# Four-layer network on eight cores: layer 3's head and tail in another order, one barrier fewer after layers 1 to 3, four fills instead of eight at the end of layer 2

## The chip, the cores and the metric

One Trainium2 chip, one program on all 8 cores. Each core takes one batch entry of 512 tokens by 128 features and no core sends anything to another. The metric is the device time in microseconds of the slowest core, over repeated runs of the same program.

## What is computed

The reference is a chain of four layers on `x` (512 tokens, 128 features). Each layer normalises `x` and adds the results of two branches to it:

```python
xn = layernorm(x); x = x + L0_attn(xn) + L0_ffn(xn)   # attention, local attention
xn = layernorm(x); x = x + L1_attn(xn) + L1_ffn(xn)   # long convolution, soft mixture of experts
xn = layernorm(x); x = x + L2_attn(xn) + L2_ffn(xn)   # gated memory, FP4 linear layers
xn = layernorm(x); x = x + L3_attn(xn) + L3_ffn(xn)   # two state-space scans, top-1 mixture
```

The change lies mostly in layer 3. Its first branch normalises `xn` again and runs a selective scan forwards (direction `f`) and backwards (direction `b`), 256 inner channels and 16 states each:

```python
def mamba(x):                                # once per direction, with weights of its own
    xp, z = split(x @ W_in.T)                # 2 x 256 channels
    xc = silu(causal_conv4(xp) + b_conv)
    dt, B, C = split(xc @ W_x.T)             # 8, 16, 16 rows
    dt = softplus(dt @ W_dt.T + b_dt)
    h[t] = h[t-1] * exp(dt * A) + dt * xc * B;  y = sum_n(h * C) + xc * D
    return (y * silu(z)) @ W_out.T
x + 0.5 * (mamba_f(xn) + flip(mamba_b(flip(xn))))
```

The second branch picks one of 8 experts for each token and adds `gelu(xn @ W1 + b1) @ W2 + b2` of that expert.

## The kernel before, in words

Features lie on the 128 partitions and the 512 tokens along the free dimension, so that `x`, `xn` and `h` are tiles of 128 by 512 in float32. A layer is a `Stage`: it allocates its tiles and semaphores, opens a block with one instruction list for each engine, and closes it. The block's end is a barrier of all five engines. Then `Stage.__exit__` (lines 121 to 129) lets SyncE clear the stage's semaphores (line 127) and puts a second barrier behind it (line 128), so that the next layer may be given the same semaphores.

Within a layer there is no scheduler: each engine's list is written out by hand, and where two branches share an engine, `take_turns` deals their steps out alternately.

`fill` (lines 186 to 193, matmuls at line 192) issues bf16 matmuls of 128 by 512 whose result nobody reads. They stand where TensorE would have nothing to do. Layer 2 ends with 8 of them, behind its last real matmul (`layer2`, line 1995).

Layer 3, head (`tensor_project`, `scalar_project`, `vector_project`). PSUM is one tile of eight banks. `tensor_in(i, half)` (line 2087) makes two banks: half 0 is `xp` of direction i (banks 0, 1 for `f`, 4, 5 for `b`), half 1 is `z` (banks 2, 3 and 6, 7). ScalarE copies `xp` out (line 2210), VectorE does the four taps of the convolution from it (lines 2263 and 2265), ScalarE applies Silu to the convolution (`scalar_x`, line 2189) and to `z` (`scalar_z`, line 2196). `tensor_x` (line 2100) makes the rows for dt, B and C in the first bank of the direction, from which ScalarE takes the dt rows (`scalar_xdt`, line 2201) and VectorE the B and C rows; `split` (lines 2281 to 2288, seven steps, each of which needs the one before) cuts these into three bf16 parts. `tensor_dt` (line 2115) and a Softplus on ScalarE (line 2222) make dt. VectorE's list is: convolution `f`, convolution `b`, `split(0)`, `split(1)`, `inputs(0)` (line 2294), then the loop. The expert branch's masks come in between: TensorE transposes the choice (line 2442), ScalarE copies it out (lines 2500 to 2503), TensorE spreads it over 8 masks through banks 2, 3, 6 and 7 (line 2449), and ScalarE copies each out (line 2506).

Layer 3, loop: 32 units, 16 states in each direction. For each, TensorE spreads the B row (line 2150), VectorE multiplies (line 2317) and runs two scans (line 2327), GpSimd multiplies both halves by the C row (lines 2365 and 2370) and sums channel half 0 (line 2377), TensorE sums channel half 1 in bank 7 through the identity (line 2171). The experts' matmuls (lines 2477 and 2487) and Gelus are dealt in between. `s_norm_cen` holds in this part of the layer the chosen expert's result (`sel`), which VectorE fills by masks (line 2549).

Layer 3, tail. After the last unit's scans VectorE does the last product of half 1 itself (line 2333), then two products with `z` (`gate`, line 2304), TensorE the last two output matmuls (line 2182), and VectorE adds half of bank 0 to `x` (line 2339). GpSimd has added `sel` to `x` (line 2559) ahead of its own last unit. Then come the block's barrier, the clearing, the second barrier, and the DMA of the result (line 2648).

## Time and profile before

| what | us |
|---|---|
| median of 3 runs | 673.65 |
| lowest and highest of them | 667.45 and 687.94 |
| the profiled execution's own time | 667.74 |
| its span, on the slowest core (core 6) | 665.9 |
| spans of the eight cores | 659.3 to 665.9 |

The span runs from a core's first to its last instruction; 1.8 us of the profiled execution's time lie outside it. "PEclk", or the granted clock, is the share of TensorE's full 2.4 GHz that it was given: 1.00 is 2.4 GHz, 0.50 is 1.2 GHz. A float32 matmul of 512 columns shows as two records.

### The profile page before, as it was taken

The numbers are of one execution on the slowest core, as the hardware profiler recorded it, in microseconds if no ns is written. First come the engines' busy times: TensorE is split into PE (matmuls) and PEld (weight loads), VectorE is DVE, ScalarE is ACT, GpSimd is POOL, SyncE is SP. The second block draws the span as 40 slices with busy tenths as digits, with TensorE's granted clock in tenths as the row PEclk, the third lists the DMA queues.
The fourth block names the chain that finished last, engine by engine and source line by source line (L and its number), as shares of the span: only waits on it lengthen the run. The fifth ranks groups of instructions, "written<-read, shape, count | busy, mean of one in ns | idle before, by whom it ended". The sixth has DMA issues, their size and how long they took to land. (4 is left out here: it accounts for less than half of the span.)

```text
span 665.9 us, 7071 instructions; the slowest of 8 cores (659.3 to 665.9 us)
## 1 busy us (share of the span) xinstructions
PE 575.0 (86%) x1887; PEld 260.8 (39%) x1887; DVE 487.8 (73%) x980; ACT 340.3 (51%) x715; POOL 275.9 (41%) x268
## 2 busy tenths in 40 slices
PE   5878788898987988779999998998989889797985
PEld 2444343333543443344444544334552234232431
DVE  3798887657868788456778562695737799999994
ACT  0446688574567797323241212645615878646510
POOL 0472235333973454200000000331121499999994
PEclk9897697868986799897999999999997789989987
DMA  8950002221122124150131100000040246444330
GB/s 236 359 189 0 1 0 49 47 49 40 38 58 49 32 41 81 32 176 1 48 94 48 47 1 0 0 1 0 1 126 0 68 62 100 92 126 69 73 49 16
DMA packets 43271, 41.66 MB, mean 63 GB/s; under 512 B 35776, under 2 KB 36032, under 8 KB 42592
## 3 DMA queue, kind: packets, MB, share of 16 engines
q1 hardware_dynamic: 43232, 41.21, 25.4%
q8 instruction: 16, 0.26, 0.2%
q14 instruction: 23, 0.19, 0.1%
HBM read 32.48 MB, written 0.33 MB: 49 GB/s over the span
## 5 line engine op out<-in xcount | busy, mean ns | idle before, releaser
L2327 DVE TENSOR_TENSOR_SCAN s_ss_st<-s_ss_da,s_banks 128x512 f32<-128x512 f32 x64 | 74.5, 1205 | 0.8
L563 POOL TENSOR_SCALAR s_exps<-s_exps,s_inv 128x512 bf16<-128x512 bf16 x64 | 45.1, 712 | 59.4 <-DVE s_inv L633 59.4
L875 POOL TENSOR_TENSOR s_loc_work<-s_loc_work,s_loc_tot 128x384 f32<-128x384 f32 x32 | 27.9, 872 | 51.4 <-DVE s_loc_tot L1009 51.4
L616 DVE TENSOR_SCALAR_CACHE_REDUCE s_scores<-s_att_s 128x512 bf16<-128x512 f32 x64 | 43.5, 680 | 5.6 <-PE s_att_s L508 5.5
L284 POOL TENSOR_TENSOR s_sc_n_rstd<-s_sc_n_var,held_pack 128x4 f32<-128x4 f32 x3 | 3.0, 1007 | 99.8 <-DVE s_sc_n_var L278 99.8
L539 ACT ACTIVATE s_exps<-s_scores 128x512 bf16<-128x512 bf16 x64 | 39.8, 622 | 6.8 <-DVE s_scores L619 6.4
L2365 POOL TENSOR_TENSOR s_ss_hc<-s_ss_st,s_ss_cs 128x512 f32<-128x512 f32 x32 | 41.0, 1281 | 5.0 <-DVE s_ss_st L2327 4.6
L2487 PE MATMUL s_banks<-s_hid,s_experts 128*128 128x512 f32 x64 | 33.6, 651 | 8.6 <-DVE s_norm_cen L2549 8.6
L1412 DVE TENSOR_TENSOR s_hid<-s_gate,s_u_ps 128x512 f32<-128x512 f32 x32 | 22.0, 686 | 25.1 <-PE s_u_ps L1331 22.1
L549 ACT ACTIVATE s_junk_act<-s_exps 128x512 bf16<-128x512 bf16 x64 | 39.6, 618 | 0.1
L2370 POOL TENSOR_TENSOR s_ss_hc<-s_ss_st,s_ss_cs 128x512 f32<-128x512 f32 x31 | 39.4, 1271 | 0.0
L2171 PE MATMUL s_banks<-s_ss_hc,held_pack 128*128 128x512 f32 x64 | 36.3, 650 | 3.0 <-DVE s_ss_hc L2333 1.9
L1358 ACT ACTIVATE s_gate<-s_g_ps 128x512 f32<-128x512 f32 x32 | 18.4, 595 | 37.1 <-PE s_g_ps L1297 33.6
L2477 PE MATMUL s_banks<-xn,s_experts 128*128 128x512 f32 x64 | 34.4, 662 | 2.3 <-ACT s_hid L2519 2.3
L1331 PE MATMUL s_u_ps<-s_weighted_x,s_experts 128*128 128x512 f32 x64 | 34.4, 621 | 0.8 <-DVE s_weighted_x L1405 0.8
L2519 ACT ACTIVATE s_hid<-s_banks,held_pack 128x512 f32<-128x512 f32 x32 | 21.9, 687 | 25.2 <-PE s_banks L2477 25.1
L1297 PE MATMUL s_g_ps<-xn,s_experts 128*128 128x512 f32 x64 | 33.6, 609 | 0.0
L508 PE MATMUL s_att_s<-s_att_k,s_att_q 64*128 64x512 bf16 x64 | 25.9, 420 | 7.8 <-DVE s_scores L616 4.5
L865 POOL TENSOR_TENSOR s_loc_rn<-s_loc_ss,held_pack 128x8 f32<-128x8 f32 x16 | 27.6, 1725 | 11.9 <-DVE s_loc_ss L960 11.9
L531 ACT ACTIVATE s_rot<-s_att_s 128x512 bf16<-128x512 f32 x32 | 17.4, 596 | 28.7 <-PE s_att_s L469 26.8
L795 PE MATMUL s_loc_bank<-s_loc_k,s_loc_q 64*128 64x192 f32 x128 | 24.9, 434 | 6.9 <-DVE s_loc_work L1001 6.1
L1001 DVE SCALAR_TENSOR_TENSOR s_loc_work<-s_loc_bank,s_loc_rn,held_pack_early 128x192 f32<-128x192 f32 x64 | 23.4, 407 | 8.5 <-PE s_loc_bank L795 8.4
(478 smaller groups left out, 1376.4 us busy)
## 6 DMA issues: line engine op xcount, KB each, us to landing
s_ss_cs<-held_c SPq DMA_DIRECT2D x32, 256.0 KB, 4.4
s_experts<-in_moe SPq DMA_DIRECT2D x8, 768.0 KB, 5.1
held_pack<-in_pack SPq DMA_DIRECT2D x1, 4947.5 KB, 39.9
s_experts<-in_moe SPq DMA_DIRECT2D x8, 512.0 KB, 6.3
held_pack_early<-in_pack_early SPq DMA_DIRECT2D x1, 3050.0 KB, 26.5
held_pack_early<-in_pack_early SPq DMA_DIRECT2D x1, 1357.0 KB, 9.1
held_packb<-in_packb SPq DMA_DIRECT2D x1, 1320.2 KB, 14.6
held_pack_early<-in_pack_early SPq DMA_DIRECT2D x1, 1024.0 KB, 17.2
```

Of the source, the lines that this page charges most:

```text
L539: act.activation(self.ex[:, u % self.EXPS, :], self.sc[:, u % self.SCORES, :], ACT.Exp).then_inc(self.e_ready, 1)
L549: act.activation(self.junk_act[:, :], self.ex[:, u % self.EXPS, :], ACT.Copy, accum_out=self.stat(self.tot, u)).then_inc(self.summed_act, 1)
L563: pool.tensor_scalar(row, row, self.stat(self.inv, u), 1.0, ALU.mult, ALU.mult).then_inc(self.scaled, 1)
L616: dve.tensor_scalar(row, self.s_ps[u % 2][:, :], 1.0, MASKED, ALU.mult, ALU.max, accum_out=top).then_inc(self.s_copied, 1)
L1297: pe.matmul(self.g_ps[m % 2][:, :], self.ring[:, e % self.SLOTS, n * P:(n + 1) * P], self.k.xn[:, :], start=True, stop=True).then_inc(self ...
L1331: pe.matmul(self.u_ps[m % 2][:, :], self.ring[:, e % S, DFF + n * P:DFF + (n + 1) * P], self.xs[:, e, :], start=True, stop=True).then_inc( ...
L2171: pe.matmul(y, w("ident"), self.hc[:, j % self.HCS, 1, :], start=False, stop=(n == N_STATE - 1)).then_inc(self.ysum, 1)
L2327: dve.tensor_tensor_scan(self.st[:, r, c, way], self.da[:, u % self.DEEP, c, way], self.dbu[:, c, way], 0.0, ALU.mult, ALU.add).then_inc(s ...
L2365: pool.tensor_tensor(self.hc[:, h, 0, :], self.st[:, r, 0, :], row, ALU.mult).then_inc(self.hc0_out, 1)
L2370: pool.tensor_tensor(self.hc[:, h, 1, :], self.st[:, r, 1, :], row, ALU.mult).then_inc(self.hc1_out, 1)
L2477: pe.matmul(self.h_ps[m % 2], self.ring[:, e % S, n * P:(n + 1) * P], self.k.xn[:, :], start=True, stop=True).then_inc(self.h_in, 1)
L2487: ins = pe.matmul(self.y_ps, self.ring[:, e % self.SLOTS, DFF + c * P:DFF + (c + 1) * P], self.hid[:, e % self.PAIR, c, :], start=(c == 0) ...
```

## The change

1. Stages of layers 1 to 3 keep their semaphores until the next stage has ended, so that no barrier is needed behind the clearing. Layer 0 keeps its second barrier.
2. Layer 2 ends with 4 fills.
3. Layer 3's head: TensorE makes `z` of direction `b` before the masks, and `tensor_x(1)` and ScalarE's `scalar_x(1)` stand ahead of dt and `z` of direction `f`. The masks use banks 2 to 5 and so wait until all of `xp` is copied out.
4. Layer 3's tail: the add of `sel` to `x` moves from GpSimd to TensorE, as a matmul of twice the identity into bank 0, and 4 and 3 fills stand around TensorE's last sum.

```diff
 class Stage:
     def __exit__(self, *a):
                 self.nc.sync.sem_clear(range(lo, hi))
-            self.nc.all_engine_barrier()
+            if self.held is None:
+                self.nc.all_engine_barrier()
+            else:
+                while self.held:
+                    self.held.pop().close()
+                self.held.append(self.sem_ctx)
...
 def layer2(k):
-                fill(k, pe, mem.k_ps, 8)
+                fill(k, pe, mem.k_ps, 4)
...
 class StateSpace:
     def tensor_x(self, pe, i):
         pe.wait_ge(self.in_out, CI * (i + 1))
         if i == 0:
-            pe.wait_ge(self.in_out, 2 * CI)
-            fill(self.k, pe, self.banks[5], 3)
+            pe.wait_ge(self.z_out, CI)
+            fill(self.k, pe, self.banks[7], 2)
...
     def tensor_dt(self, pe, i):
         pe.wait_ge(self.xdt_out, i + 1)
-        pe.wait_ge(self.in_out, 2 * CI)
         if i:
-            pe.wait_ge(self.z_out, CI)
+            pe.wait_ge(self.z_out, 2 * CI)
...
     def tensor_project(self, pe, mix):
         self.tensor_in(pe, 1, 0)
-        mix.tensor_masks(pe, 0)
-        mix.tensor_masks(pe, 1)
+        self.tensor_in(pe, 1, 1)
+        mix.tensor_masks(pe, 0, self.in_out)
+        mix.tensor_masks(pe, 1, self.in_out)
         self.tensor_x(pe, 0)
         pe.wait_ge(mix.mask_out, EXPERTS)
         self.tensor_in(pe, 0, 1)
+        self.tensor_x(pe, 1)
         self.tensor_dt(pe, 0)
-        self.tensor_in(pe, 1, 1)
-        self.tensor_x(pe, 1)
         self.tensor_dt(pe, 1)
-        pe.wait_ge(self.z_out, 2 * CI)
         fill(self.k, pe, self.banks[6], 5)
...
     def tensor(self, pe, mix):
                 else:
+                    mix.tensor_add(pe, banks[0])
+                    pe.wait_ge(self.dbu_out, self.NU)
+                    fill(k, pe, banks[1], 4)
                     pe.wait_ge(self.hc_last, 1)
...
             yield
+        fill(k, pe, banks[1], 3)
         for c in range(CI):
             pe.wait_ge(self.gated, 2 + c)
...
     def scalar_project(self, act, mix):
+        self.scalar_z(act, 1)
         mix.scalar_masks(act, 0)
         self.scalar_x(act, 0)
         mix.scalar_masks(act, 1)
         self.scalar_xdt(act, 0)
+        self.scalar_x(act, 1)
         self.scalar_z(act, 0)
-        self.scalar_x(act, 1)
-        self.scalar_z(act, 1)
         self.scalar_xdt(act, 1)
...
 class Top1Mixture:
     def tensor_masks(self, pe, half, in_out):
         if half == 0:
             pe.wait_ge(self.cw_out, 1)
+            pe.wait_ge(in_out, 2 * CI)
...
+    def tensor_add(self, pe, bank):
+        pe.wait_ge(self.y_out, EXPERTS)
+        pe.wait_ge(self.twice_out, 1)
+        pe.matmul(bank, self.twice[:, :], self.sel, start=False, stop=False)
...
     def scalar_masks(self, act, half):
+        else:
+            act.activation(self.twice[:, :], self.k.w("ident"), ACT.Copy, scale=2.0).then_inc(self.twice_out, 1)
...
     def gpsimd(self, pool):
         pool.tensor_tensor(x, x, self.k.xn[:, :], ALU.add).then_inc(self.added, 1)
-        for _ in range(self.outputs(EXPERTS - 1)):
-            yield
-        pool.wait_ge(self.y_out, EXPERTS)
-        pool.wait_ge(self.added, 1)
-        pool.tensor_tensor(x, x, self.sel, ALU.add).then_inc(self.added, 1)
         yield
...
 def layer3(k):
-Top1Mixture(k, s, banks[4:6], banks[6], banks[2:4] + banks[6:8], buffers)
+Top1Mixture(k, s, banks[4:6], banks[6], banks[2:6], buffers)
```

TensorE in layer 3's head, before. Line 2087 is `tensor_in`, 2442 to 2449 are the masks, 192 fills, 2100 `tensor_x` and 2115 `tensor_dt`.

```order
L2087 MATMUL s_banks<-h,held_pack 128x512 x4
L2442 MATMUL s_banks<-held_pack,s_chosen 8x128 x4
L2444 MATMUL s_banks<-held_pack 8x128
L2449 MATMUL s_banks<-s_chosen_t,fold 128x512 x8
L192 MATMUL s_banks<-xnb 128x512 x3
L2100 MATMUL s_banks<-s_ss_xcf,s_ss_wx 40x512 x2
L2087 MATMUL s_banks<-h,held_pack 128x512 x2
L2115 MATMUL s_banks<-s_ss_xdtf,held_pack 128x512 x2
L2087 MATMUL s_banks<-h,held_pack 128x512 x2
L2100 MATMUL s_banks<-s_ss_xcb,s_ss_wx 40x512 x2
L2115 MATMUL s_banks<-s_ss_xdtb,held_pack 128x512 x2
```

The same place now; the same five are lines 2093, 2452 to 2459, 198, 2106 and 2120.

```order
L2093 MATMUL s_banks<-h,held_pack 128x512 x6
L2452 MATMUL s_banks<-held_pack,s_chosen 8x128 x4
L2454 MATMUL s_banks<-held_pack 8x128
L2459 MATMUL s_banks<-s_chosen_t,fold 128x512 x8
L198 MATMUL s_banks<-xnb 128x512 x2
L2106 MATMUL s_banks<-s_ss_xcf,s_ss_wx 40x512 x2
L2093 MATMUL s_banks<-h,held_pack 128x512 x2
L2106 MATMUL s_banks<-s_ss_xcb,s_ss_wx 40x512 x2
L2120 MATMUL s_banks<-s_ss_xdtf,held_pack 128x512 x2
L2120 MATMUL s_banks<-s_ss_xdtb,held_pack 128x512 x2
```

`z` of `b` (two of the matmuls from `h`) has gone ahead of the masks, and `tensor_x(1)`, from `s_ss_xcb`, ahead of both `tensor_dt`.

TensorE in layer 3's tail, before: from the output matmuls of direction `f` (line 2182, from `s_ss_ysf`) to the end of the list.

```order
L2150 MATMUL s_banks<-s_ss_bcb,fold 128x512
L2171 MATMUL s_banks<-s_ss_hc,held_pack 128x512
L2494 MATMUL s_banks<-s_chosen_f,s_b_t 128x512
L2182 MATMUL s_banks<-s_ss_ysf,held_pack 128x512 x2
L2171 MATMUL s_banks<-s_ss_hc,held_pack 128x512 x3
L2182 MATMUL s_banks<-s_ss_ysb,held_pack 128x512 x2
L2572 UNCONDITIONAL_BRANCH
```

And now: line 2190 are the output matmuls, 2178 the sums, 2506 is `tensor_add` and 198 are fills.

```order
L2154 MATMUL s_banks<-s_ss_bcb,fold 128x512
L2178 MATMUL s_banks<-s_ss_hc,held_pack 128x512
L2510 MATMUL s_banks<-s_chosen_f,s_b_t 128x512
L2190 MATMUL s_banks<-s_ss_ysf,held_pack 128x512 x2
L2178 MATMUL s_banks<-s_ss_hc,held_pack 128x512 x2
L2506 MATMUL s_banks<-s_norm_cen,s_twice 128x512
L198 MATMUL s_banks<-xnb 128x512 x4
L2178 MATMUL s_banks<-s_ss_hc,held_pack 128x512
L198 MATMUL s_banks<-xnb 128x512 x3
L2190 MATMUL s_banks<-s_ss_ysb,held_pack 128x512 x2
L2585 UNCONDITIONAL_BRANCH
```

One float32 matmul and four fills stand now before the last sum, and three fills between it and the last output matmuls.

GpSimd's last instructions, before: line 2559 adds `sel` to `x`.

```order
L2365 TENSOR_TENSOR s_ss_hc<-s_ss_st,s_ss_cs 128x512
L2370 TENSOR_TENSOR s_ss_hc<-s_ss_st,s_ss_cs 128x512
L2377 TENSOR_TENSOR s_ss_ysb<-s_ss_ysb,s_ss_hc 128x512
L2559 TENSOR_TENSOR x<-x,s_norm_cen 128x512
L2365 TENSOR_TENSOR s_ss_hc<-s_ss_st,s_ss_cs 128x512
L2377 TENSOR_TENSOR s_ss_ysb<-s_ss_ysb,s_ss_hc 128x512
L2572 UNCONDITIONAL_BRANCH
```

And now: the add is gone, and the last unit's product (line 2373) stands right behind the sum of the unit before.

```order
L2373 TENSOR_TENSOR s_ss_hc<-s_ss_st,s_ss_cs 128x512
L2378 TENSOR_TENSOR s_ss_hc<-s_ss_st,s_ss_cs 128x512
L2385 TENSOR_TENSOR s_ss_ysb<-s_ss_ysb,s_ss_hc 128x512
L2373 TENSOR_TENSOR s_ss_hc<-s_ss_st,s_ss_cs 128x512
L2385 TENSOR_TENSOR s_ss_ysb<-s_ss_ysb,s_ss_hc 128x512
L2585 UNCONDITIONAL_BRANCH
```

## Rows read from the trace of the kernel before

**Rows 1.** The page: busy time, share of the span and instructions of each engine.

```profile
PE 575.0 (86%) x1887; PEld 260.8 (39%) x1887; DVE 487.8 (73%) x980; ACT 340.3 (51%) x715; POOL 275.9 (41%) x268
```

**Rows 2.** Span and mean granted clock of two cores.

```profile
core 3: 659.3 us, clock 0.923
...
core 6: 665.9 us, clock 0.902
```

**Rows 3.** Timeline, core 6, ends of layers 1 and 2: start, length, engine, line, [idle before].

```profile
408.87 1.10 PE L233 MATMUL s_bank<-x,held_pack 128*128 128x256 f32 x4 [0.81 <-PEq L128]
...
485.23 1.89 PE L192 MATMUL s_bank<-xnb 128*128 128x512 bf16 x8
...
485.50 0.69 DVE L1974 TENSOR_TENSOR x<-x,s_bank 128x512 f32<-128x512 f32 x1 [3.35 <-PE s_bank L1832]
...
488.20 1.10 PE L233 MATMUL s_banks<-x,held_pack 128*128 128x256 f32 x4 [1.08 <-PEq L128]
```

**Rows 4.** Lines 128 and 127, core 6: ns, at the ends of layers 1, 2, 3.

```profile
L128 PEldq DRAIN  x1: 13/13/13, 408.5 to 408.5; - x1
...
L128 PEldq DRAIN  x1: 13/13/13, 487.5 to 487.5; - x1
...
L127 SPq EVENT_SEMAPHORE_RANGE_CLEAR  x3: 33/49/118, 663.0 to 663.2; - x3
```

**Rows 5.** Timeline, core 6, layer 3's head.

```profile
505.25 0.57 ACT L2500 ACTIVATE s_chosen_t<-s_banks 8x512 bf16<-8x512 f32 x1
...
509.34 5.05 DVE L2265 SCALAR_TENSOR_TENSOR s_ss_da<-s_ss_xpb,held_pack,s_ss_da 128x512 f32<-128x512 f32 x6
...
510.98 3.64 PE L2100 MATMUL s_banks<-s_ss_xcf,s_ss_wx 128*40 128x512 f32 x4
...
517.39 1.32 ACT L2189 ACTIVATE s_ss_xcb<-s_ss_da,held_pack 128x512 f32<-128x512 f32 x2
...
520.61 1.91 PE L2100 MATMUL s_banks<-s_ss_xcb,s_ss_wx 128*40 128x512 f32 x4
...
522.56 0.68 DVE L2281 COPY s_ss_xpb<-s_banks 32x512 f32<-32x512 f32 x1 [3.16 <-PE s_banks L2100]
...
528.26 1.23 DVE L2317 TENSOR_TENSOR s_banks<-s_ss_xcf,s_banks 128x1024 f32<-128x1024 f32 x1
```

**Rows 6.** Windows, core 6, head: busy us by engine, granted clock (third from last).

```profile
512.00:514.00 2.00, 2.00 (x4) 0.23 (x2) 1.96 (x4) 0.16 (x1) 0.00 (x0) 0.50 0.00 0
```

**Rows 7.** Lines 2317 and 2339, core 3: ns min/median/max, first and last start.

```profile
L2317 DVE TENSOR_TENSOR s_banks<-s_ss_xcf,s_banks x16: 1228/1230/1230, 520.9 to 581.2; 128x1024 f32<-128x1024 f32 x16
...
L2339 DVE SCALAR_TENSOR_TENSOR x<-s_banks,x x1: 691/691/691, 655.2 to 655.2; 128x512 f32<-128x512 f32 x1
```

**Rows 8.** Timeline, core 6, layer 3's tail.

```profile
652.91 1.26 POOL L2559 TENSOR_TENSOR x<-x,s_norm_cen 128x512 f32<-128x512 f32 x1
653.97 0.75 DVE L2333 TENSOR_TENSOR s_ss_hc<-s_ss_st,s_ss_cs 128x512 f32<-128x512 f32 x1
654.12 1.72 POOL L2365 TENSOR_TENSOR s_ss_hc<-s_ss_st,s_ss_cs 128x512 f32<-128x512 f32 x1
...
654.77 1.70 PE L2171 MATMUL s_banks<-s_ss_hc,held_pack 128*128 128x512 f32 x2 [1.86 <-DVE s_ss_hc L2333]
...
657.22 0.69 DVE L2304 TENSOR_TENSOR s_ss_ysb<-s_ss_ysb,s_ss_zb 128x512 f32<-128x512 f32 x1 [2.50 <-POOL s_ss_ysb L2377]
657.83 0.68 DVE L2304 TENSOR_TENSOR s_ss_ysb<-s_banks,s_ss_zb 128x512 f32<-128x512 f32 x1
...
657.96 3.78 PE L2182 MATMUL s_banks<-s_ss_ysb,held_pack 128*128 128x512 f32 x4 [1.49 <-DVE s_ss_ysb L2304]
...
661.78 0.69 DVE L2339 SCALAR_TENSOR_TENSOR x<-s_banks,x 128x512 f32<-128x512 f32 x1 [3.27 <-PE s_banks L2182]
```

**Rows 9.** Windows, core 6, tail, columns as in rows 6.

```profile
654.00:656.00 2.00, 1.23 (x2) 0.30 (x2) 0.72 (x1) 0.00 (x0) 1.92 (x3) 0.80 0.00 0
...
658.00:660.00 2.00, 2.00 (x3) 0.97 (x4) 0.51 (x1) 0.00 (x0) 0.00 (x0) 0.50 0.00 0
```

More of the change, by code:

```diff
@@ L96, with __init__ @@
     opened = 0
-    def __init__(self, nc):
-        self.nc, self.ctx, self.sems = nc, ExitStack(), []
+    def __init__(self, nc, held=None):
+        self.nc, self.ctx, self.sems, self.held = nc, ExitStack(), [], held
+        self.sem_ctx = self.ctx if held is None else ExitStack()
         Stage.opened += 1
@@ L116, in sem @@
     def sem(self, name):
-        s = self.ctx.enter_context(self.nc.semaphore(self.name(name)))
+        s = self.sem_ctx.enter_context(self.nc.semaphore(self.name(name)))
         self.sems.append(s)
@@ L1421, in layer1 @@
     nc = k.nc
-    with Stage(nc) as s:
+    with Stage(nc, k.held) as s:
         sc_bank = s.psum("sc_bank", [P, T])[:, :]
@@ L1980, in layer2 @@
     nc = k.nc
-    with Stage(nc) as s:
+    with Stage(nc, k.held) as s:
         banks = [s.psum(f"bank{i}", [P, T])[:, :] for i in range(6)]
@@ L2194, in scalar_z @@
         for c in range(CI):
-            act.wait_ge(self.in_z, CI * i + c + 1)
+            act.wait_ge(self.in_z, CI * (1 - i) + c + 1)
             act.activation(self.z[i][:, c, :], self.bank(i, CI + c), ACT.Silu).then_inc(self.z_out, 1)
@@ L2337, in vector @@
         dve.wait_ge(self.o_in, 1)
-        dve.wait_ge(mix.added, 2)
+        dve.wait_ge(mix.added, 1)
         done(dve.scalar_tensor_tensor(k.x[:, :], banks[0], 0.5, k.x[:, :], ALU.mult, ALU.add))
@@ L2378, in gpsimd @@
             if u == N_STATE - 1:
-                pool.wait_ge(self.z_out, CI)
+                pool.wait_ge(self.z_out, 2 * CI)
                 pool.wait_ge(self.sum_out, N_STATE)
@@ L2405, in __init__ @@
         self.sel, self.mask = buffers[0], s.sb("mask", [P, E, T], mybir.dt.uint8)
+        self.twice, self.twice_out = s.sb("twice", [P, P]), s.sem("top_twice_out")
         self.cw_f, self.b2_t = s.sb("chosen_f", [E, T]), s.sb("b2_t", [E, P])
@@ L2435, in tensor_logits, with tensor_masks @@
         ins.then_inc(self.lg_in, 1)
-    def tensor_masks(self, pe, half):
+    def tensor_masks(self, pe, half, in_out):
         if half == 0:
             pe.wait_ge(self.cw_out, 1)
+            pe.wait_ge(in_out, 2 * CI)
             for t in range(NT):
@@ L2565, in layer3 @@
     nc = k.nc
-    with Stage(nc) as s:
+    with Stage(nc, k.held) as s:
         psum = s.psum("banks", [P, 8, T])
@@ L2570, in layer3 @@
         norm = Norm(k, s, "main", k.x[:, :], k.xn[:, :], banks[0], buffers=buffers, bank2=banks[1], spare=banks[4])
-        ssm, mix = StateSpace(k, s, banks, psum[:, 2:4, :], buffers), Top1Mixture(k, s, banks[4:6], banks[6], banks[2:4] + banks[6:8], buffers)
+        ssm, mix = StateSpace(k, s, banks, psum[:, 2:4, :], buffers), Top1Mixture(k, s, banks[4:6], banks[6], banks[2:6], buffers)
         with nc.Block() as block:
@@ L2672, in build @@
             k.drop(packed_early(), packed_bf16())
+        k.held = []
         for stage in STAGES:
             stage(k)
+        k.held.pop().close()
         store_output(k, out, output_stored)
```

## The prediction

> **What bounds the kernel now.** The page's first part comes first: TensorE is busy for 86% of the span and VectorE for 73%, and neither is full [rows 1]. So no engine's total sets the time, and a change is worth what it takes from the chain of waits at its own place. I read three places in the timeline of core 6, the slowest.
>
> At the ends of layers 1 and 2 the chain goes through the barriers. TensorE's last fill of layer 2 ends at 485.23 + 1.89 = 487.12, VectorE's last add to x at 485.50 + 0.69 = 486.19, and layer 3's first matmul starts at 488.20, having waited 1.08 for the two barriers [rows 3]. TensorE arrives at the second of them at 487.5 [rows 4].
>
> In layer 3's head VectorE is the thread. Its convolution of b ends at 509.34 + 5.05 = 514.39, `split(0)` can start when `tensor_x(0)` is done at 510.98 + 3.64 = 514.62, then VectorE idles for 3.16 until `tensor_x(1)` gives it `split(1)` at 522.56, and the loop's first product comes at 528.26 [rows 5].
>
> In the loop nothing is changed up to its last two units. It takes 661.78 - 528.26 = 133.5 on core 6 from its first product to the last add, and 655.2 - 520.9 = 134.3 on core 3 [rows 5, 7, 8], though these two cores meet their low-clock stretches at different times. So I let it move as a block.
>
> In the tail GpSimd is the thread, then TensorE: GpSimd adds `sel` to x from 652.91 for 1.26, only then makes its last product (654.12, 1.72) and its sum, so that the first `gate` starts at 657.22; the last two output matmuls take 3.78 from 657.96, at a granted clock of 0.50, which is 1.2 GHz [rows 8, 9].
>
> **The change part by part.** All sums are made against the profiled execution: span 665.9, own time 667.74.
>
> *Barriers.* At the end of layer 1 TensorE reaches the second barrier at 408.5 and starts its first matmul at 408.87; at the end of layer 2 it is 487.5 and 488.20 [rows 3, 4]. Without that barrier it goes from there to its branch and its first weight load, which I put at 0.05 to 0.1: gains 0.3 and 0.6. At the end of layer 3 the three clears run until 663.2 on SyncE, which also issues the output's DMA, and the clears stay ahead of it [rows 4]; the barrier behind them is all that goes, 0.1 to 0.3, taken as 0.15. Sum 1.05, with 0.3 and 1.5 as the ends.
>
> *Four fills fewer.* Eight take 1.89, so four take 0.95 [rows 3]. They lie on the path, since TensorE ends at 487.12 and VectorE at 486.19. With four, TensorE ends at 486.18, just beside VectorE, which is the late one from here: 0.93. Their cover, if any, is the clock: without them the clock could drop sooner in layer 3's norm. At half clock the mean matmul of 1.10 in layer 3's first row of rows 3 takes as much again, so the lower end is a loss of about 0.2 net.
>
> *Head.* `z` of b goes ahead of the masks: two matmuls, 1.91 by the four records of `tensor_x(1)` at full clock [rows 5]. ScalarE has the two Silus done just as the transposes arrive, so its first mask copy goes from 505.25 to about 507.1, and all of the masks with it. The convolution of f is done long before the Silus of xc reach it, so `scalar_x(0)` also moves by 1.9. TensorE fills with two matmuls instead of three, 0.24 less at full clock and 0.47 at half [rows 3], so `tensor_x(0)` moves by 1.5: 512.5 to 516.1 if its clock is 0.50 as it was [rows 5, 6]. `split(0)` starts 1.5 later, at 516.1, and takes what it took before, 4.78 (from 514.62 to the start of the wait of 3.16, 519.40), until 520.9 [rows 5]. Meanwhile `scalar_x(1)` now stands right behind the dt copy: 516.7 to 518.05 instead of 517.39 to 518.7. `tensor_in(0, 1)` fills TensorE until 517.9, `tensor_x(1)` runs from 518.1 to 520.0 instead of 520.61 to 522.5. So `split(1)` no longer waits for TensorE but follows `split(0)` at once, at 520.9 instead of 522.56, a gain of 1.7. From the start of `split(1)` to the loop's first product it took 5.70, so that comes at 526.6. ScalarE must keep up with its dt copy, Softpluses and first exponentials: they hang on `tensor_x(1)`, which comes 2.5 earlier, 0.8 more than VectorE gains. VectorE stays the thread: 1.7. Ends: 0 if `tensor_x(0)` slips by another 1.7, and 3.5 if the clock is full there, since then `split(0)` starts at 514.6 as before. I take 1.8, near the end that the rows give for this core. `twice` adds a copy on ScalarE, at most the 0.57 of the mask copy [rows 5], while it would wait for TensorE. The waits for `z_out` of 2 and 4 and for all of `in_out` are met before their instructions come up; behind the first stands `tensor_x(0)`, and it would be late if ScalarE's two Silus were.
>
> *Tail.* With the add gone, GpSimd's last product starts at 652.95 instead of 654.12. The other one of its costs is the neighbour: the product took 1.72 beside VectorE's last product (653.97) where its usual time is that of the add, 1.26 [rows 8]. Now the two overlap at another place, product against product's end or sum against product, and I leave the loss of 0.46 in the sum. So: product until 654.2, sum until 655.5, plus 0.45, and the first gate starts at 656.0 instead of 657.22, ends at 656.7, and the second at 657.3. TensorE: last-but-one sum done at 652.9, `tensor_add` 0.86, four fills 0.95, until 654.7; last sum after VectorE's product at 654.77, 0.86 at full clock, until 655.6; three fills until 656.35; output matmuls at 656.7 and, at full clock, 1.91 in all, until 658.6; last add at 658.65 instead of 661.78. Gain 3.1. Of this 1.2 is GpSimd's add and 1.9 is the clock: the two matmuls at 1.2 GHz took 3.78 [rows 8, 9], and the clock fell before them while TensorE had stood idle for 1.86 and then for 1.49 [rows 8]. Those two gaps are what the add and the seven fills close.
>
> The Trainium skill, SBUF — State Buffer, "SBUF: two separate sides", says that a VectorE instruction with two SBUF inputs and a GpSimd instruction that reads SBUF take turns at a shared port, and the one that started first holds it to its end. The stretched product agrees with it (1.72 against 1.26). By that rule VectorE's last product would also wait for GpSimd's, the sum then for it, and the tail would give back 0.7 instead of 0.45, a gain of 2.85.
>
> Sum: 1.05 + 0.93 + 1.8 + 3.1 = 6.9. 667.74 - 6.9 = 660.8; I say 661.0. The runs shown lie at 667.45, 673.65 and 687.94, so the median is 5.9 above the profiled execution, and the range leaves room for a part of that upwards. A measurement of this kernel can tell about 2%, 13 us, from no change.
>
> **The rivals.**
>
> *The clock is low in the tail all the same.* For it: it fell to 0.80 in the window from 654 to 656, before the output matmuls [rows 9], and no row here shows that fills of 0.24 hold it. Against it: TensorE would have had no gap over 0.3 from 650 on. Then the outputs take 3.78, the fills and the last sum twice as long, and the tail gains 1.0 instead of 3.1: 663.1.
>
> *The head gives nothing.* ScalarE's masks come 1.9 later, and `tensor_x(0)`, the thread's only supplier at that place, with them. If half clock holds through `tensor_in(0, 1)` too, then `split(0)` is 1.5 late and `split(1)` waits again: 662.8.
>
> *Slower: the loop doesn't move as a block.* Its TensorE-bound stretches would fall into low clock. A low-clock stretch like that around 512 [rows 6] cost at least 1.7 in `tensor_x(0)` alone (3.64 against 1.91) [rows 5]; with 3 for a whole one, an estimate, the gain of 6.9 is eaten from the third on, and three give 661 + 9 = 670. Against it: cores 3 and 6 differ in clock (0.923, 0.902) [rows 2] and their loops by 0.8 [rows 5, 7, 8].
>
> *Much faster.* If every core ran with core 3's clock, the span would start from 659.3 and not 665.9 [rows 2]: 661 - 6.6 = 654.4. Nothing in the change asks for it.
>
> **How the numbers follow.** Forecast 0.60, low clock in the tail 0.18, head without gain 0.12, slower 0.05, much faster 0.05. The range goes from 657 (a head of 3.5 and a tail of 3.5) up to 669 (both first rivals together, 665, and 4 of scatter). Faster by over 2% needs under 654.4, which is most of the last rival: 0.05. Slower by over 2% needs over 681, which no case reaches by itself: 0.02. The rest, 0.93, lies within.
>
> **What would show each step.** Layer 3's first matmul starts about 0.3 after VectorE's last add of layer 2 and four fills. VectorE has no wait of 3.16 between `split(0)` and `split(1)`, and the loop's first product comes 39.5 after the start of layer 2's last add (now 528.26 - 485.50 = 42.8, less 0.9 of fills, 0.6 of barrier and 1.8 of head). The span from there to the last add is 130.4, not 133.5. The output matmuls at the end take 1.9 at a granted clock of 1.00. The prediction is wrong if the loop's length changes by more than 1 beside the tail, if the last matmuls run at 0.50, or if a core other than the slowest now sets the time with a loss in layers 0 to 2, which the change does not touch.

## The result, and the profile after

The changed kernel takes 661.58 us (median of 6 runs, 659.71 to 664.63), the kernel before, beside it, 670.88 (6 runs, 667.45 to 710.24). The ratio, taken like every ratio below over the executions in which no die was slowed down, is 0.9907, with an interval from 0.9879 to 0.9935: 4 to 8 us of 668, less than 2%, and the number forecast was 661.0. The profiled execution took 664.63, with a span of 662.9.

The first look is again at the page's busy times and at the cores' spans and clocks:

```profile
span 662.9 us, 7028 instructions; the slowest of 8 cores (653.0 to 662.9 us)
PE 580.5 (88%) x1873; PEld 264.4 (40%) x1891; DVE 490.3 (74%) x980; ACT 340.7 (51%) x716; POOL 273.2 (41%) x267
```

```profile
core 3: 653.0 us, clock 0.922
...
core 6: 662.9 us, clock 0.883
```

The spans differ by 3.0 on core 6 and by 6.3 on core 3 [rows 2]. The reason for the 3.0 is not in the change: on core 6 layer 2's last add starts at 490.44 instead of 485.50 [rows 3], behind layers that the change leaves as they were but for a barrier. On the other cores that start lay between 480.3 and 487.2 before and lies between 480.4 and 489.2 now. So from here on I measure on each core from the start of that add: to the loop's first product (the head), on to its last product (the loop), and on to the last add (the tail). The rows "before" and "after" are what 5 of 8 cores showed before and 7 of 8 after, within 0.2; cores 2, 3 and 5 of before, whose heads ran at other clocks, stand by themselves. Core 4 of after has a loop of 120.7 and a total of 169.5.

| us | head | loop | of it, first to 16th product | tail | total |
|---|---|---|---|---|---|
| before | 42.8 | 122.1 | 59.0 | 11.4 | 176.3 |
| before, core 2 | 41.4 | 121.7 | 58.8 | 11.4 | 174.6 |
| before, cores 3 and 5 | 40.6, 40.5 | 122.8, 123.5 | 60.3, 60.2 | 11.4, 10.1 | 174.8, 174.1 |
| forecast | 39.5 | 122.1 | 59.0 | 8.3 | 169.9 |
| after | 40.2 | 119.9 | 57.4 | 8.4 | 168.5 |

The gain here is 7.8, where the forecast has 6.4; on cores 2, 3 and 5 it is only 5.6 to 6.2. The timeline of core 6 gives it place by place. The end of layer 2 [rows 3]:

```profile
490.39 0.81 PE L198 MATMUL s_bank<-xnb 128*128 128x512 bf16 x3
490.44 0.69 DVE L1980 TENSOR_TENSOR x<-x,s_bank 128x512 f32<-128x512 f32 x1 [3.35 <-PE s_bank L1838]
...
491.64 1.10 PE L239 MATMUL s_banks<-x,held_pack 128*128 128x256 f32 x4 [0.45 <-PEq L1992]
```

From VectorE's add to layer 3's first matmul it is 1.2 instead of 2.7: 1.5, where 1.55 was forecast. At the end of layer 1 the same distance went from 1.64 to 1.22. The head [rows 5]:

```profile
514.49 3.23 PE L2106 MATMUL s_banks<-s_ss_xcf,s_ss_wx 128*40 128x512 f32 x4
...
519.72 1.88 PE L2106 MATMUL s_banks<-s_ss_xcb,s_ss_wx 128*40 128x512 f32 x4
...
522.92 0.68 DVE L2289 COPY s_ss_xpb<-s_banks 32x512 f32<-32x512 f32 x1
...
527.10 2.38 POOL L2302 TENSOR_TENSOR s_ss_xcb<-s_ss_dtb,s_ss_xcb 128x1024 f32<-128x1024 f32 x1 [6.10 <-ACT s_ss_dtb L2230]
527.31 3.26 DVE L2302 TENSOR_TENSOR s_ss_xcf<-s_ss_dtf,s_ss_xcf 128x1024 f32<-128x1024 f32 x1
...
528.34 6.85 ACT L2246 ACTIVATE s_ss_da<-s_ss_dtf,held_pack 128x512 f32<-128x512 f32 x11
...
530.66 1.23 DVE L2325 TENSOR_TENSOR s_banks<-s_ss_xcf,s_banks 128x1024 f32<-128x1024 f32 x1
```

`split(1)` starts at 522.92 without a wait, as forecast; the 3.16 are gone. But VectorE's product of dt and xc for `f` takes 3.26 instead of 1.23: it ends at 530.57, 1.09 after the same product of GpSimd for `b` (527.10 + 2.38 = 529.48), which had begun 0.21 earlier. Before, VectorE began first, by 0.02, and it was GpSimd that took longer:

```profile
526.94 1.23 DVE L2294 TENSOR_TENSOR s_ss_xcf<-s_ss_dtf,s_ss_xcf 128x1024 f32<-128x1024 f32 x1
526.96 3.43 POOL L2294 TENSOR_TENSOR s_ss_xcb<-s_ss_dtb,s_ss_xcb 128x1024 f32<-128x1024 f32 x1 [7.00 <-ACT s_ss_dtb L2222]
```

In the loop's first units, before (VectorE's products are line 2317, its expansion matmul 2150, the experts' first products 2477, the Gelus 2519):

```profile
538.19 1.26 ACT L2519 ACTIVATE s_hid<-s_banks,held_pack 128x512 f32<-128x512 f32 x2
538.93 4.54 PE L2477 MATMUL s_banks<-xn,s_experts 128*128 128x512 f32 x6 [2.27 <-ACT s_hid L2519]
539.45 1.23 DVE L2317 TENSOR_TENSOR s_banks<-s_ss_xcf,s_banks 128x1024 f32<-128x1024 f32 x1
...
543.31 0.38 PE L2150 MATMUL s_banks<-s_ss_bcf,fold 96*128 96x512 bf16 x1
...
543.78 1.23 DVE L2317 TENSOR_TENSOR s_banks<-s_ss_xcf,s_banks 128x1024 f32<-128x1024 f32 x1 [0.74 <-PE s_banks L2150]
```

and after (now lines 2325, 2154, 2487 and 2537):

```profile
538.33 1.26 ACT L2537 ACTIVATE s_hid<-s_banks,held_pack 128x512 f32<-128x512 f32 x2
539.07 3.09 PE L2487 MATMUL s_banks<-xn,s_experts 128*128 128x512 f32 x6 [0.23 <-ACT s_hid L2537]
...
541.85 1.23 DVE L2325 TENSOR_TENSOR s_banks<-s_ss_xcf,s_banks 128x1024 f32<-128x1024 f32 x1
...
545.58 1.23 DVE L2325 TENSOR_TENSOR s_banks<-s_ss_xcf,s_banks 128x1024 f32<-128x1024 f32 x1
```

Before, TensorE waits 2.27 for a Gelu, and the six records behind it take 4.54; the granted clock there, one window of 2 us in each kernel (columns as in rows 6), was

```profile
540.00:542.00 2.00, 2.00 (x3) 0.75 (x3) 1.97 (x3) 0.69 (x1) 2.00 (x3) 0.50 0.75 67
```

```profile
540.00:542.00 2.00, 1.99 (x5) 0.58 (x4) 1.87 (x3) 1.38 (x2) 2.00 (x3) 1.00 0.05 7
```

1.2 GHz before and 2.4 after. The burst starts 10.7 after the loop's first product before and 8.4 after it now, since ScalarE's first exponential came 4.8 earlier, counted from layer 2's last add, and VectorE's first product only 2.5. VectorE's fifth product comes 4.33 after the fourth before and 3.73 after it now. The tail [rows 8, 9]:

```profile
653.19 1.27 POOL L2373 TENSOR_TENSOR s_ss_hc<-s_ss_st,s_ss_cs 128x512 f32<-128x512 f32 x1
...
654.04 0.81 PE L198 MATMUL s_banks<-xnb 128*128 128x512 bf16 x3
654.19 0.81 DVE L2341 TENSOR_TENSOR s_ss_hc<-s_ss_st,s_ss_cs 128x512 f32<-128x512 f32 x1
654.54 1.59 POOL L2385 TENSOR_TENSOR s_ss_ysb<-s_ss_ysb,s_ss_hc 128x512 f32<-128x512 f32 x1
...
656.17 0.69 DVE L2312 TENSOR_TENSOR s_ss_ysb<-s_ss_ysb,s_ss_zb 128x512 f32<-128x512 f32 x1 [1.16 <-POOL s_ss_ysb L2385]
...
656.91 1.99 PE L2190 MATMUL s_banks<-s_ss_ysb,held_pack 128*128 128x512 f32 x4
...
658.94 0.69 DVE L2347 SCALAR_TENSOR_TENSOR x<-s_banks,x 128x512 f32<-128x512 f32 x1 [1.48 <-PE s_banks L2190]
```

The output matmuls take 1.99 instead of 3.78, and the windows from 652 to 660 all show a granted clock of 1.00.

### The profile page after: what moved, and what is told of

It is laid out like the page before. It is cut to its first block and busy times, and to the rows that moved or that the text cites. A ratio compares the mean times of both kernels' runs of the same rounds, so it can differ in the third digit from the quotient of the medians.

```text
span 662.9 us, 7028 instructions; the slowest of 8 cores (653.0 to 662.9 us)
## 1 busy us (share of the span) xinstructions
PE 580.5 (88%) x1873; PEld 264.4 (40%) x1891; DVE 490.3 (74%) x980; ACT 340.7 (51%) x716; POOL 273.2 (41%) x267
## 5 line engine op out<-in xcount | busy, mean ns | idle before, releaser
L569 POOL TENSOR_SCALAR s_exps<-s_exps,s_inv 128x512 bf16<-128x512 bf16 x64 | 45.1, 712 | 60.4 <-DVE s_inv L639 60.4
L881 POOL TENSOR_TENSOR s_loc_work<-s_loc_work,s_loc_tot 128x384 f32<-128x384 f32 x32 | 27.9, 872 | 48.8 <-DVE s_loc_tot L1015 48.8
L2497 PE MATMUL s_banks<-s_hid,s_experts 128*128 128x512 f32 x64 | 36.5, 700 | 10.7 <-DVE s_norm_cen L2567 10.7
L1418 DVE TENSOR_TENSOR s_hid<-s_gate,s_u_ps 128x512 f32<-128x512 f32 x32 | 21.9, 686 | 25.1 <-PE s_u_ps L1337 22.1
L555 ACT ACTIVATE s_junk_act<-s_exps 128x512 bf16<-128x512 bf16 x64 | 39.5, 618 | 0.1
L2378 POOL TENSOR_TENSOR s_ss_hc<-s_ss_st,s_ss_cs 128x512 f32<-128x512 f32 x31 | 39.5, 1273 | 0.0
L1337 PE MATMUL s_u_ps<-s_weighted_x,s_experts 128*128 128x512 f32 x64 | 34.4, 620 | 0.8 <-DVE s_weighted_x L1411 0.8
L2178 PE MATMUL s_banks<-s_ss_hc,held_pack 128*128 128x512 f32 x64 | 33.2, 600 | 1.6 <-POOL s_ss_hc L2378 1.4
L2487 PE MATMUL s_banks<-xn,s_experts 128*128 128x512 f32 x64 | 32.9, 634 | 0.3 <-ACT s_hid L2537 0.2
L801 PE MATMUL s_loc_bank<-s_loc_k,s_loc_q 64*128 64x192 f32 x128 | 25.1, 437 | 6.1 <-DVE s_loc_work L1007 5.2
L925 ACT ACTIVATE s_loc_work<-s_loc_work,s_loc_nm 128x192 f32<-128x192 f32 x64 | 28.4, 447 | 2.4 <-DVE s_loc_nm L1011 2.3
```

The lines of the kernel that those rows point to most:

```text
L555: act.activation(self.junk_act[:, :], self.ex[:, u % self.EXPS, :], ACT.Copy, accum_out=self.stat(self.tot, u)).then_inc(self.summed_act, 1)
L569: pool.tensor_scalar(row, row, self.stat(self.inv, u), 1.0, ALU.mult, ALU.mult).then_inc(self.scaled, 1)
L1337: pe.matmul(self.u_ps[m % 2][:, :], self.ring[:, e % S, DFF + n * P:DFF + (n + 1) * P], self.xs[:, e, :], start=True, stop=True).then_inc( ...
L2178: pe.matmul(y, w("ident"), self.hc[:, j % self.HCS, 1, :], start=False, stop=(n == N_STATE - 1)).then_inc(self.ysum, 1)
L2378: pool.tensor_tensor(self.hc[:, h, 1, :], self.st[:, r, 1, :], row, ALU.mult).then_inc(self.hc1_out, 1)
L2487: pe.matmul(self.h_ps[m % 2], self.ring[:, e % S, n * P:(n + 1) * P], self.k.xn[:, :], start=True, stop=True).then_inc(self.h_in, 1)
```

## The experiments

All distances are measured as in the table, on the cores that agree within 0.1.

**1. The tail without its fills.** The seven fills in the tail are left out; they compute nothing that is used.

```diff
                     mix.tensor_add(pe, banks[0])
-                    pe.wait_ge(self.dbu_out, self.NU)
-                    fill(k, pe, banks[1], 4)
                     pe.wait_ge(self.hc_last, 1)
...
-        fill(k, pe, banks[1], 3)
         for c in range(CI):
```

> The changed kernel without the 4 and 3 fills of the tail; the add by TensorE stays. Last product of the loop to the last add was 11.4 us before and is 8.3 in the changed kernel. Theory (the fills hold the clock): the last output matmuls run at a granted clock of 0.50 and take 3.8 instead of 2.0, and that distance is about 10.1. Rival (GpSimd's add and the tensor_add matmul alone close enough of the gap): they take 2.0 at 1.00, and it stays 8.3.

The tail takes 9.8 to 10.0 on seven cores, with the output matmuls at 3.4 to 3.6:

```profile
650.51 1.12 PE L2176 MATMUL s_banks<-s_ss_hc,held_pack 128*128 128x512 f32 x2 [1.06 <-DVE s_ss_hc L2338]
651.61 0.69 DVE L2309 TENSOR_TENSOR s_ss_ysb<-s_ss_ysb,s_ss_zb 128x512 f32<-128x512 f32 x1 [1.15 <-POOL s_ss_ysb L2382]
...
652.35 3.57 PE L2187 MATMUL s_banks<-s_ss_ysb,held_pack 128*128 128x512 f32 x4 [0.72 <-DVE s_ss_ysb L2309]
```

Only the output matmuls differ from the rows after. Core 5, whose clock stayed full there without any fill (592 ns a record, 1057 to 1061 on the others), has a tail of 8.4. So the fills are worth 1.6 and cost nothing, and their worth is the clock. (This kernel ran twice, 666.73 and 679.88, which is too little for a ratio.)

**2. The tail as before**: no fills, no `tensor_add`, GpSimd adds `sel` again.

```diff
-                    mix.tensor_add(pe, banks[0])
-                    pe.wait_ge(self.dbu_out, self.NU)
-                    fill(k, pe, banks[1], 4)
...
-        fill(k, pe, banks[1], 3)
...
+        for _ in range(self.outputs(EXPERTS - 1)):
+            yield
+        pool.wait_ge(self.y_out, EXPERTS)
+        pool.wait_ge(self.added, 1)
+        pool.tensor_tensor(x, x, self.sel, ALU.add).then_inc(self.added, 1)
```

> The changed kernel with the old tail (GpSimd adds, no fills, no tensor_add). Theory: the last product to the last add goes from 8.3 back to 11.4, all else stays, and the time is 3.1 us above the changed kernel's, about 0.5%. Rival (the tail's gain is partly paid elsewhere, by the copy of twice the identity in the head): less than 2.5.

Tail 11.4 to 11.5, total 171.6: the tail's part is worth 3.1, 1.6 of it the clock and 1.5 GpSimd's add. In time 666.58 (10 runs), a ratio of 0.9937 [0.9900, 0.9974] to before. Core 5 kept its full clock here too, without fills, and has a tail of 9.6: at full clock the add alone costs 1.3, and the rest, 1.8, is the clock. Core 7 alone has a head of 41.6 and a total of 172.9. VectorE's product of dt and xc took its usual 1.22 there, but the cast ahead of it 2.60 instead of 0.42, beside GpSimd's product; the fifth experiment shows the same.

**3. The head as before**: the order of `tensor_project` and `scalar_project`, the masks' banks and the waits of before. Only TensorE's list is shown.

```diff
         self.tensor_in(pe, 1, 0)
-        self.tensor_in(pe, 1, 1)
         mix.tensor_masks(pe, 0, self.in_out)
...
         self.tensor_in(pe, 0, 1)
-        self.tensor_x(pe, 1)
         self.tensor_dt(pe, 0)
+        self.tensor_in(pe, 1, 1)
+        self.tensor_x(pe, 1)
         self.tensor_dt(pe, 1)
```

> The changed kernel with the old order of the head (the copy of twice the identity stays). Theory: layer 2's last add to the loop's first product is 41.3 (42.8 before, less 1.5 for barrier and fills) instead of 40.3, and the loop from its first to its last product goes from 119.9 back to about 122.1, since ScalarE then has no lead for its first Gelus; together 3.2 us slower. Rival (the loop's 2.2 come from elsewhere, the clock's phase): the loop stays at 120 and the kernel is 1.0 slower.

The total is 170.1, so the reordered head is worth 1.6, but not in the head: the loop's first product comes at 40.1, against 40.2 with the new order and 41.3 expected. `split(1)` starts at 34.4 here and at 32.5 with the new order, ScalarE's first exponential at 40.0 and at 37.9: both moved by 2, and the loop's first product did not. The gain is in the loop, 121.7 against 119.9, 1.8. (Core 5, with a head of 41.3, is left out.) In time: 666.27 (10 runs), 0.9931 [0.9892, 0.9970].

**4. GpSimd's product second.** The changed kernel, with one wait: GpSimd's product for `b` starts when VectorE's for `f` is done.

```diff
     def inputs(self, eng, i):
+        if i:
+            eng.wait_ge(self.xw_out[0], 1)
         eng.wait_ge(self.soft_out, CI * (i + 1))
```

> The changed kernel, but GpSimd's product of dt and xc for direction b waits until VectorE's for direction f is done (one semaphore wait). In the changed kernel GpSimd starts 0.2 us earlier and VectorE's takes 3.26 instead of 1.23. Theory (the two take turns, and the one that starts second stands still): VectorE's takes 1.23 again, and layer 2's last add to the loop's first product falls from 40.3 to 38.3. Of these 2.0 the loop gives back what ScalarE's lead had saved it: with full clock at the first Gelus at most 1.0, so 1 to 2 us faster in all. Rival (all of the lead is needed): the loop grows by 2.0 and nothing is gained. Second rival (the 3.26 has another cause, the product being slower for a reason of its own): it stays 3.26.

```profile
518.11 1.23 DVE L2304 TENSOR_TENSOR s_ss_xcf<-s_ss_dtf,s_ss_xcf 128x1024 f32<-128x1024 f32 x1
...
519.42 2.36 POOL L2304 TENSOR_TENSOR s_ss_xcb<-s_ss_dtb,s_ss_xcb 128x1024 f32<-128x1024 f32 x1 [7.62 <-DVE s_ss_xcf L2304]
519.98 1.23 DVE L2327 TENSOR_TENSOR s_banks<-s_ss_xcf,s_banks 128x1024 f32<-128x1024 f32 x1 [0.64 <-PE s_banks L2154]
```

On core 3, above, neither product is stretched, and the head takes 38.7 instead of 40.4, where 38.3 was expected (38.7 on cores 3 to 7, 1.5 less than the 40.2 of most cores after; 39.6 on cores 0 to 2, where `split(1)` itself came 1.2 later). The total is 167.1 on cores 3 to 5, 168.0 to 168.4 on the rest. So the stall is what kept the head from gaining, and the loop gives back 0.2. The next to end there is TensorE's expansion matmul, for which VectorE now waits 0.64. The runs' times scattered (680.68 in the median of 5, 0.9877 [0.9781, 0.9973]) and tell nothing.

**5. A barrier at each layer's end again**, and **6. eight fills at the end of layer 2 again.** Each is one edit of the changed kernel.

```diff
-        k.held = []
+        k.held = None
         for stage in STAGES:
             stage(k)
-        k.held.pop().close()
```

```diff
-                fill(k, pe, mem.k_ps, 4)
+                fill(k, pe, mem.k_ps, 8)
```

> The changed kernel with the second barrier behind layers 1 to 3 again. Layer 2's last add to layer 3's first matmul was 2.7 us before and is 1.2 in the changed kernel, with four fills fewer. Theory: 0.6 of the 1.5 comes back (1.8 to 1.9), and the last add to the output's DMA goes from 1.5 back to 1.7. Rival (the clearing stays in the way of the next layer in any case): it stays 1.2.

> The changed kernel with eight fills at the end of layer 2. Theory: layer 2's last add to layer 3's first matmul goes from 1.2 to 2.1, and layer 3's norm (first matmul to the first matmul of tensor_in) stays at 11.9, so the four fills were paid for nothing. Rival (the fills did hold the clock, in another phase): the norm changes too, by 0.5 or more.

With the barriers layer 3's first matmul comes at 2.0 instead of 1.2, and layer 2's 1.63 after its add instead of 1.22; with eight fills the former comes at 1.9. So the barrier is 0.8 there, 0.4 at the end of layer 1 and 0.2 ahead of the output's DMA (1.7 against 1.5 from the last add to its issue), and the four fills are 0.7. Layer 3's norm keeps its 11.9 with eight fills. But both kernels have a total of 170.3, 1.8 above the changed one: the head takes 41.7, the loop 120.3. `tensor_x(0)` comes 1.0 later in both, and then its copy 1.4. Of the loop's growth with the barriers 0.4 is one interval, from the tenth product to the eleventh: 4.1 on every core of all four kernels with the second barriers (before, 5, 7 and 9) and 3.7 on every core of the other eight. What VectorE waits for there was not found. In both, too, what is held up beside GpSimd's product is another instruction than in the changed kernel. Core 0 of the fifth:

```profile
518.88 2.59 POOL L2302 TENSOR_TENSOR s_ss_xcb<-s_ss_dtb,s_ss_xcb 128x1024 f32<-128x1024 f32 x1 [5.44 <-ACT s_ss_dtb L2230]
519.30 2.46 DVE L2296 CAST s_ss_bcb<-s_ss_hc 32x512 bf16<-32x512 f32 x1
...
521.79 1.23 DVE L2302 TENSOR_TENSOR s_ss_xcf<-s_ss_dtf,s_ss_xcf 128x1024 f32<-128x1024 f32 x1
```

Here the cast ahead of VectorE's product, 0.42 elsewhere, took 2.46: not the product alone can be held up, but this cast too. (In the sixth, cores 4 and 5 had a lower clock before layer 3, and on core 3 that cast came late; its numbers are of the other five.) The fifth took 662.09 (1 run) and the sixth 679.41 (3 runs), too few for a ratio.

**7. The kernel before, with VectorE's product second**: VectorE waits for GpSimd's, so that the loop starts 2.4 later and ScalarE's exponentials do not.

```diff
     def inputs(self, eng, i):
+        if i == 0:
+            eng.wait_ge(self.xw_out[1], 1)
         eng.wait_ge(self.soft_out, CI * (i + 1))
```

> The kernel before, with VectorE's product of dt and xc for f made to wait for GpSimd's for b, as it in effect does in the changed kernel. Layer 2's last add to the loop's first product goes from 42.8 to about 45.2. Theory (a late VectorE costs little, because ScalarE's exponentials and Gelus then lead it): the loop's f half shrinks from 59.0 to about 57.4, and the distance from layer 2's last add to the last add grows by only 0.8, from 176.3 to 177.1. Rival (the changed kernel's shorter loop comes from ScalarE reaching its first Gelu earlier in absolute time and from the clock there, not from VectorE's delay): the f half stays 59.0 and the distance is 178.7.

The head goes from 42.8 to 45.1 and the loop from 122.1 to 120.2 on cores 2 and 4; the total is 176.8, 0.5 more than before (the total expected was 177.1, with 57.4 for the loop's first half, which takes 57.7; the one run took 671.11). On the other cores the head takes 43.0 and the loop 120.2 to 121.1. So the loop that starts 2.4 later is 1.9 shorter, as after the change. I read that as slack in VectorE's part of the loop; the ninth experiment tells it otherwise.

**8. GpSimd second, and fills between the masks.** The fourth with fills between the mask matmuls, for which bank 1 is handed to `tensor_masks`; TensorE was to come to `tensor_x(0)` at full clock.

```diff
             pe.transpose(self.mask_ps[2][0:EXPERTS, 0:P], self.k.w("b2"), self.k.w("ident")).then_inc(self.turned, 1)
+            fill(self.k, pe, bank, 4)
             pe.wait_ge(self.cw_t_out, 3)
...
             if half:
+                fill(self.k, pe, bank, 1)
                 pe.wait_ge(self.mask_out, e - 3)
```

> The changed kernel with GpSimd's product second, and 8 more fills in TensorE's waits for the masks. With GpSimd second alone, layer 2's last add to the last add is 167.1 on five cores and 168.4 on three. Theory (the low clock in the head begins because TensorE waits for the masks): tensor_x(0) takes 1.9 instead of 3.2, VectorE's copy of its rows comes at 26.6 instead of 27.4, and the distance is 166.2 to 166.5 on all cores. Rival (eight small fills are too few): the clock falls all the same, and it stays 167.1 or grows by the fills.

`tensor_x(0)` takes 2.69 instead of 3.23, but starts at 25.1 instead of 24.1, and its copy at 27.9, where the fourth had it at 27.3. The head stays at 38.7: the expectation falls, the fills cost on TensorE what they give in clock. VectorE comes 0.6 later than in the fourth and no longer waits 0.64 for the expansion matmul. What they bring is evenness: all 8 cores have a total of 167.2 to 167.3, about what the fourth had on three. In time it is 661.66 (6 runs), 0.9870 [0.9824, 0.9915], and that interval does not part it from the changed kernel.

**9 and 10. Eight fills ahead of the experts' first burst behind a Gelu.** After these eight, one thing stood out: the six records behind the first Gelu took 4.35 to 5.49 on every core of before and of the third experiment, 16 of 16, and 2.99 to 3.10 on all 48 cores of the changed kernel and of experiments 4 to 8. So was the lead of ScalarE the cause, or only the clock? Both kernels without a lead got the same edit:

```diff
     def tensor_hidden(self, pe, m):
+        if m == 2:
+            fill(self.k, pe, self.y_ps, 8)
         if m >= 2:
             pe.wait_ge(self.hid_out, m - 1)
```

> The kernel before, with eight bf16 fills on TensorE ahead of the first six matmuls of the experts that wait for a Gelu (its unit 4). In the kernel before these six wait 2.27 to 3.5 for ScalarE and then take 4.4 to 5.5; in every kernel with ScalarE ahead of VectorE they take 3.0 to 3.1. Theory (the loop's loss is the low clock of this one burst): with the idle time filled the six take 3.1, the loop's first half 57.4 to 57.6 instead of 59.0, the loop 120.3 instead of 122.1, the distance from layer 2's last add 174.6 instead of 176.3 on the cores with a head of 42.8. Rival (ScalarE's late Gelus hold VectorE whatever the clock): the loop stays at 122.1 and the total at 176.3. Second rival (the fills run at half clock and are late themselves, 3.8 for eight): the six start up to 1.5 later and the loop is 123 or more.

> The changed kernel with the head as before (as in the third experiment) and the same eight fills ahead of the burst. That one had head 40.1, loop 121.7, total 170.1, and the six took 4.48 after an idle time of 3.47. Theory (the burst's clock): the six take 3.1, the loop 120.3, the total 168.8, so that the reordered head is worth 0.3 once this burst is fast. Rival (the lead of ScalarE itself): 121.7 and 170.1 stay. Second rival: with an idle time of 3.47 eight fills of 1.9 leave 1.6 and the clock still falls: the six over 4, and 121.7.

The burst in the third experiment (core 6), and in the ninth (core 4) with its fills:

```profile
532.82 4.48 PE L2488 MATMUL s_banks<-xn,s_experts 128*128 128x512 f32 x6 [3.47 <-ACT s_hid L2538]
```

```profile
533.59 1.89 PE L192 MATMUL s_banks<-xnb 128*128 128x512 bf16 x8
...
536.03 3.09 PE L2479 MATMUL s_banks<-xn,s_experts 128*128 128x512 f32 x6 [0.55 <-ACT s_hid L2521]
```

And in the tenth (core 6):

```profile
530.90 1.89 PE L198 MATMUL s_banks<-xnb 128*128 128x512 bf16 x8
...
534.54 3.09 PE L2490 MATMUL s_banks<-xn,s_experts 128*128 128x512 f32 x6 [1.75 <-ACT s_hid L2540]
```

| us | head | loop | of it, first half | tail | total |
|---|---|---|---|---|---|
| 9, before and fills, cores 0 and 4 | 42.8 | 120.2 | 57.7 | 11.4 | 174.5 |
| the same, the other six | 40.5 to 40.6 | 120.9 to 121.0 | 57.7 | 10.7 or 11.4 | 172.2 to 172.9 |
| 10, head as before and fills, all cores | 40.1 | 119.9 | 57.4 | 8.4 | 168.3 |

The six take 3.09 on all 16 cores, with the heads and the lead left as they were. The loop is 1.9 shorter where the head is 42.8 (120.2 against 122.1), and 1.9 to 2.6 where it is 40.5 (120.9 against the 122.8 and 123.5 of cores 3 and 5 before); in the tenth it is 119.9, as in the changed kernel. The tenth has a total of 168.3, 0.2 under the changed kernel with its reordered head; in time it is 661.42 (4 runs), 0.9903 [0.9883, 0.9923], and the ninth 666.20 (6 runs), 0.9966 [0.9949, 0.9984]. So the loop's 1.8 between the third experiment and the changed kernel come back by filling ahead of this one burst: 1.2 of them in the first half and 0.6 at the step from `f` to `b`, from the 16th product to the 17th (4.85 in the third, 4.21 in the tenth). That step isn't tied to the burst alone, since it stays at 4.8 to 4.9 on the six cores of the ninth. The reordered head, stall and all, is then worth nothing; with GpSimd second and the mask fills it is worth 1.1 (168.3 against the 167.2 of the eighth). The seventh is explained too: it has the loop of the ninth, 120.2, with its six at 3.09 on all cores, and its late start is paid in full (176.8 against 174.5). The loop has next to no slack for a late VectorE.

## Why the prediction was right, and where it was wrong

The time was right, but two steps behind it were wrong: what the reordered head brings, and that the loop keeps its length. By the prediction's own sign, a loop that changes by more than 1, its account failed, and that the sum came near is in part luck.

*Barriers and fills: right at their places.* 1.5 of 1.55 at the end of layer 2 (the barrier 0.8 of 0.6, the fills 0.7 of 0.93), 0.4 of 0.3 at the end of layer 1, 0.2 of 0.15 ahead of the output's DMA. That they reach the end at more than their size (1.8 each, experiments 5 and 6) was not forecast. In the head they are worth 2.7 where 1.5 was forecast (42.8 before, 40.1 in experiment 3, which has both without the reordering): TensorE reaches `tensor_x(0)` at another clock on those cores. Part of it is shared: undone one by one, the four parts of the change give 1.8 + 1.8 + 1.6 + 3.1 = 8.3, and together 7.8.

*The head, "VectorE stays the thread: 1.7": wrong.* The orders on TensorE and ScalarE did what was worked out: `tensor_x(0)` later by 1.0 (forecast 1.5), `split(1)` earlier by 1.9 (1.7). The step that failed was "From the start of `split(1)` to the loop's first product it took 5.70". It takes 7.7 now, since GpSimd's product of dt and xc begins 0.21 ahead of VectorE's, where it began 0.02 behind it. I had worked out that ScalarE comes earlier by 0.8 more than VectorE, and read that as harmless. Against experiment 3 GpSimd's product, which waits for the Softpluses of `b`, starts 2.1 earlier, and VectorE's, which stands behind the splits, 1.9: those 0.2 gave GpSimd the start. The Trainium skill (SBUF — State Buffer, "SBUF: two separate sides") has the rule that the first of two such instructions holds the port to its end; I had weighed it in the tail alone. By that rule, the traces agree: VectorE's product is the second here, and pays (3.26 against 1.23; 1.23 with GpSimd second), and so do the two rows of before above, with 3.43 on GpSimd against the 2.36 that it takes alone.

*"So I let it move as a block": wrong.* The loop is 2.2 shorter. It lost 1.8 to 1.9 before to a burst at 1.2 GHz and to what followed from it (experiments 9 and 10), and the change brought that burst to full clock by chance: nothing in the diff is at that place. ScalarE came to the loop with a lead of 2.3 over VectorE, so that TensorE waited 0.23 and not 2.27 for the Gelu. The other 0.4 is the interval that goes with the barriers (experiment 5). My evidence for the block was that cores 3 and 6 have like loops with unlike clocks; but both had this burst slow (5.49 and 4.54), so they could not show it. The errors have opposite signs. In the head the reordering brought nothing instead of 1.8, and barriers and fills 1.2 more than forecast; the loop gained 2.2 instead of 0. They add up to the 1.4 between 6.4 and 7.8, and nothing in the prediction makes them cancel.

*The tail: right in sum and nearly in its parts.* 3.0 to 3.1 of 3.1; the clock 1.6 and GpSimd's add 1.5 in the order in which experiments 1 and 2 undid them, 1.8 and 1.3 on the core that kept its clock (forecast 1.9 and 1.2). The product was not stretched (1.27) but the sum beside VectorE's product was (1.59): 0.32 given back of the 0.45 left in the sum; the other estimate, 0.7, was further off. VectorE's product, which began under GpSimd's, took 0.81, against 0.75 before. The rival with a low clock in the tail is what experiment 1 shows without the fills, and did not come true with them.

*The slower rival* asked for the loop to leave its block towards low clock. It left it, the other way.

*The total.* 7.8, 0.4 of layer 1's barrier and 0.2 of the last one make 8.4; the measured ratio allows 4.3 to 8.1 us of 667.7. Three cores of before had 1.6 to 2.2 less to gain, and layers 0 to 2 scatter by 7 to 10 among the cores in each kernel, so which core is the slowest changes from run to run. The runs here do not settle what takes the rest.

What stays open: why the burst falls to 1.2 GHz after an idle time of 2.27 in the kernel before and holds 2.4 after one of 2.77 in experiment 4. The idle time just ahead of it does not decide it by itself. In the kernel before (core 6) the last record ahead of that idle time was the first to take 0.59 instead of 1.06; in experiment 4 the records had taken 0.59 for 1.9. On cores 2, 3 and 5 of before they had taken 0.59 since the loop's first unit, and the burst behind an idle time of 3.5 was slow all the same.

## What to carry to other kernels

When a step is made earlier on one engine, look at the instructions of the other engine that start within a few tenths of it, and ask who will start first now; where that matters, set the order with a wait (1.5 in the head for one line; the runs' times could not tell it from the changed kernel). A stretch that "isn't touched" is untouched only if its engines' starts move together: list where TensorE waits for another engine in it, with the duration of what comes behind, and compare that with the same form at full clock. Fills into an idle time ahead of float32 work are cheap to try: seven gave 1.6 in the tail and eight 1.9 in the loop, and those between the masks, which made TensorE itself later by 1.0, gave nothing in the head.
